# Row numbers of an expert layer's result buffer in another order, and a quarter of its last combination on two other engines

## What was changed

Two things are changed. First, row (s, p) of the results now has the number 32 p + s: `ids` is filled accordingly, and the view of `choice_rows` that the loads use is turned, so that the four rows of a partition in a chunk are one piece of 2 KB. Second, of every chunk's four sequences VectorE combines the first three, all first choices ahead of all second choices. For the fourth ScalarE multiplies both choices in place by their weights, and GpSimd adds them to `x_all` one after the other. The stores wait for both engines.

```diff
@@ -234,7 +234,10 @@
-        fin_step, fin_done = sem("fin_step"), sem("fin_done")
+        gates_done = sem("gates_done")
+        first_added, fin_done = sem("first_added"), sem("fin_done")
+        pool_first_added, pool_fin_done = sem("pool_first_added"), sem("pool_fin_done")
+        scaled = sem("scaled")
@@ -377,13 +380,14 @@
-            yv = y_dram[0:K * T, :].rearrange("(c b p) d -> c p b d", c=K, p=P)
+            yv = y_dram[0:K * T, :].rearrange("(c p b) d -> c p b d", c=K, p=P)
             for k in range(NC):
                 for c in range(K):
                     sp.dma_start(yc[:, c, CH * k:CH * k + CH, :], yv[c, :, CH * k:CH * k + CH, :]).then_inc(yc_loaded[k], 16)
             ov = out.rearrange("b s d -> s b d")
             for k in range(NC):
-                sp.wait_ge(fin_done, CH * (k + 1))
+                sp.wait_ge(fin_done, (CH - 1) * (k + 1))
+                sp.wait_ge(pool_fin_done, k + 1)
                 sp.dma_start(ov[:, CH * k:CH * k + CH, :], xa[:, CH * k:CH * k + CH, :]).then_inc(stored, 16)
@@ -392,7 +396,7 @@
-            nc.gpsimd.iota(ids[:, :, :], [[P, B], [T, 2]], base=0, channel_multiplier=1)
+            nc.gpsimd.iota(ids[:, :, :], [[1, B], [T, 2]], base=0, channel_multiplier=B)
@@ -461,6 +465,14 @@
+            for k in range(NC):
+                s = CH * k + CH - 1
+                for c in range(K):
+                    pool.wait_ge(scaled, K * k + c + 1)
+                    wait(pool, pool_first_added, c * (k + 1))
+                    nc.gpsimd.tensor_tensor(x_all[:, cols(s)], x_all[:, cols(s)], yc[:, c, s, :],
+                                            ALU.add).then_inc(pool_fin_done if c else pool_first_added, 1)
@@ -525,6 +537,13 @@
+            act.wait_ge(gates_done, 1)
+            for k in range(NC):
+                s = CH * k + CH - 1
+                act.wait_ge(yc_loaded[k], 16 * K)
+                for c in range(K):
+                    nc.scalar.activation(yc[:, c, s, :], yc[:, c, s, :], ACT.Copy, scale=gw[:, c, s:s + 1]).then_inc(scaled, 1)
@@ -848,16 +867,20 @@
-            link(V.tensor_tensor(gw[:, 1, :], gw[:, 0, :], texp[:, :, 1], ALU.mult))
+            V.tensor_tensor(gw[:, 1, :], gw[:, 0, :], texp[:, :, 1], ALU.mult).then_inc(gates_done, 1)
+            dve.wait_ge(gates_done, 1)
             for k in range(NC):
                 dve.wait_ge(yc_loaded[k], 16 * K)
-                for s in range(CH * k, CH * k + CH):
-                    xv = x_all[:, s * D:s * D + D]
-                    V.scalar_tensor_tensor(out=xv, in0=yc[:, 0, s, :], scalar=gw[:, 0, s:s + 1], in1=xv, op0=ALU.mult, op1=ALU.add).then_inc(fin_step, 1)
-                    dve.wait_ge(fin_step, s + 1)
-                    V.scalar_tensor_tensor(out=xv, in0=yc[:, 1, s, :], scalar=gw[:, 1, s:s + 1], in1=xv, op0=ALU.mult, op1=ALU.add).then_inc(fin_done, 1)
+                mine = range(CH * k, CH * k + CH - 1)
+                for s in mine:
+                    V.scalar_tensor_tensor(out=x_all[:, cols(s)], in0=yc[:, 0, s, :], scalar=gw[:, 0, s:s + 1], in1=x_all[:, cols(s)],
+                                           op0=ALU.mult, op1=ALU.add).then_inc(first_added, 1)
+                for u, s in enumerate(mine):
+                    dve.wait_ge(first_added, (CH - 1) * k + u + 1)
+                    V.scalar_tensor_tensor(out=x_all[:, cols(s)], in0=yc[:, 1, s, :], scalar=gw[:, 1, s:s + 1], in1=x_all[:, cols(s)],
+                                           op0=ALU.mult, op1=ALU.add).then_inc(fin_done, 1)
```

## The computation

```python
x = x + tanh(g_xattn[0]) * xattn(ctx, ctx, layernorm(x), w_out, b_out)
x = x + tanh(g_ffn[0]) * ffn(layernorm(x), Wg, W1, b1, W2, b2)
...
# in ffn, for the 4096 rows: the experts idx1, idx2 of a row, its place in each, the weights w1, w2
h = gelu(einsum('ecd,edf->ecf', xe, W1) + b1[:, None, :])
ye = einsum('ecf,efd->ecd', h, W2) + b2[:, None, :]
out = ye[idx1, pos1] * (w1 * keep1)[:, None] + ye[idx2, pos2] * (w2 * keep2)[:, None]
```

## Baseline

| | |
|---|---|
| Median of 3 runs | 435.59 us (433.55 to 436.42) |
| The profiled execution | 435.74 us, of which the span is 433.9 us |
| TensorE busy | 321.6 us, 74% of the span |
| VectorE (DVE) busy | 280.0 us, 65% |
| ScalarE (ACT) busy | 215.5 us, 50% |
| GpSimd (POOL) busy | 214.1 us, 49% |
| Read and written in DRAM | 18.02 and 15.83 MB |

### Profiler output for the unedited kernel

One profiled execution on the slowest core, in us unless ns is written; L12 is line 12 of the kernel. 1 busy time (PEld: TensorE's weight loads), 2 busy tenths in 40 slices (PEclk: granted clock), 3 DMA queues, 4 the chain that ended last, 5 costly groups with the idle time before them and its releaser, 6 DMA issues.

```text
span 433.9 us, 13799 instructions
## 1 busy us (share of the span) xinstructions
PE 321.6 (74%) x4010; PEld 258.0 (59%) x4011; DVE 280.0 (65%) x1104; ACT 215.5 (50%) x644; POOL 214.1 (49%) x352
## 2 busy tenths in 40 slices
PE   1488987877887787787640299999999999999100
PEld 0245655555554554555430299999999998999000
DVE  4758987787788778766567135555554554454397
ACT  1368865666666656664410164555555554555000
POOL 4323456756666675655575044555555545555100
PEclk9999999999999999999965599999999999999655
DMA  6943322211211210000011212112222221121494
GB/s 170 303 123 100 100 87 76 75 45 68 76 61 53 74 50 17 26 27 20 30 38 53 75 50 61 56 61 60 61 64 60 58 67 52 58 61 32 121 326 133
DMA packets 46476, 33.91 MB, mean 78 GB/s; under 512 B 5046, under 2 KB 41304, under 8 KB 46432
## 3 DMA queue, kind: packets, MB, share of 16 engines
q1 hardware_dynamic: 41504, 24.65, 20.1%
q0 software_dynamic: 4352, 8.43, 5.6%
q10 hardware_dynamic: 576, 0.26, 0.2%
HBM read 18.02 MB, written 15.83 MB: 78 GB/s over the span
## 4 chain that ended last, share of the span: by engine, by line
PE 33%; issue 21%; POOL 15%; DVE 7%; ACT 6%; DMA 5%; SPq 2%; DVEq 1%; another core or an unknown queue 1%; POOLq 0%; ACTq 0%
PE main_scores L648 14%; PE main_scores L662 13%; POOL expert_rows L422 8%; DMA choice_rows<-y_s,dest 2%; DVE x_all L860 2%; ACT probs L501 2%; POOL rstd L449 2%; ACT qT L494 2%; DVE x_all L858 2%; PE max_scores L639 2%; POOL rstd L442 1%; POOL values L438 1%; POOL x_all L429 1%; DMA yc<-choice_rows 1%; PE main_scores L581 1%
## 5 line engine op out<-in xcount | busy, mean ns | idle before, releaser
L462 POOL DMA_INDIRECT choice_rows<-y_s,dest x72 | 80.4, 1116 | 89.9 <-DVE y_s L840 65.5
L519 ACT ACTIVATE hT<-main_scores,ex_cur 128x128 f32<-128x128 f32 x288 | 82.1, 368 | 77.1 <-PE main_scores L648 66.2
L718 DVE TENSOR_REDUCE negmax<-max_scores 128x8 bf16<-128x1024 f32 x64 | 77.9, 1217 | 33.5 <-remote 19.8
L501 ACT ACTIVATE probs<-main_scores 128x1024 f32<-128x1024 f32 x64 | 62.0, 1021 | 45.3 <-issue 42.8
L648 PE MATMUL main_scores<-xtT,ex_cur 128*128 128x128 f32 x576 | 81.8, 286 | 3.0 <-DVE xtT L835 1.9
L662 PE MATMUL main_scores<-w_sb,hT 128*128 x576 | 80.3, 282 | 0.4 <-ACT hT L519 0.4
L648 PEld LDWEIGHTS main_scores<-xtT,ex_cur 128*128 128x128 f32 x576 | 71.4, 195 | 9.3 <-issue 3.9
L422 POOL DMA_INDIRECT expert_rows<-xrow,slot_i x64 | 64.2, 1003 | 16.8 <-issue 16.1
L662 PEld LDWEIGHTS main_scores<-w_sb,hT 128*128 128x128 f32 x576 | 69.8, 191 | 1.8 <-issue 0.6
L830 DVE COPY ex_cur<-ex_sb 128x644 f32 x72 | 35.8, 497 | 51.0 <-issue 45.5
L622 PE MATMUL mixed<-probs,values 128*32 128x128 f32 x1024 | 43.8, 281 | 1.6 <-issue 0.2
(11 more groups left out here) (130 smaller groups left out, 480.7 us busy)
## 6 DMA issues: line engine op xcount, KB each, us to landing
xt<-expert_rows SPq DMA_DIRECT2D x72, 64.5 KB
choice_rows<-zeros SPq DMA_DIRECT2D x16, 256.0 KB
yc<-choice_rows SPq DMA_DIRECT2D x16, 256.0 KB, 4.7
ex_sb<-in_L_ffn_W_dram SPq DMA_DIRECT2D x4, 512.0 KB, 4.7
w_sb<-in_L_ffn_W_dram SPq DMA_DIRECT2D x4, 512.0 KB, 4.4
out_dram<-x_all SPq DMA_DIRECT2D x8, 256.0 KB, 3.4
x_all<-in_x_dram SPq DMA_DIRECT2D x5, 384.0 KB, 6.4
ctx_all<-in_ctx_dram SPq DMA_DIRECT2D x5, 384.0 KB, 6.6
```

What stands on the lines that cost most here:

```text
L462: nc.gpsimd.indirect_dma_start(y_dram, bass.IndirectOffsetOnAxis(ap=dest[:, v, :], axis=0), y_s[:, v, :], None, bounds_check=last_row, oob ...
L501: nc.scalar.activation(probs[:, b % 2, 2 * g:2 * g + 2, :].rearrange("p g k -> p (g k)"), E_ALL[:, 1024 * g:1024 * g + 1024], ACT.Exp, sca ...
L519: last = nc.scalar.activation(hT[:, v % 2, c, :], H_BANK[v % 2][:, c * P:c * P + P], ACT.Gelu, bias=ex_cur[:, v, FF + D + c:FF + D + c + 1])
L718: V.tensor_reduce(negmax[:, m % 3, 2 * h:2 * h + 2, 0:J], S_ALL[:, :].rearrange("p (g j k) -> p g j k", g=2, j=J), AX.X, ALU.max, negate=T ...
```

## On the chip

Faster: a run takes 1.1% less time than it did.

The changed kernel takes 430.06 us (median of 6 runs, 428.48 to 431.72), the kernel before 435.70 in the runs beside it: ratio 0.9894, 95% interval 0.9866 to 0.9922. The prediction was 429.8, the range 427.2 to 434.8. Two more sets of runs gave 0.9901 (0.9877 to 0.9924) and 0.9911 (0.9884 to 0.9939). The profiled execution took 430.78 us with a span of 428.9.

The account below looks back on a forecast made before the run. VectorE's combinations were taken to bound the last stretch: first landing 409.7 + steps 13.0 + holds 2.6 + tail 2.7 = span 428.0 against 433.9, so 429.8 us in time; range 427.2 to 434.8.

Parts of the forecast that it names:

- VectorE's steps: Last stretch: 48 combinations, none needing the one just before, at 0.27 us each, 13.0 us where 64 took 21.2.
- The holds: Last stretch: each of GpSimd's 16 adds delays VectorE by 0.16 us, 2.6 us in all.
- No interference: Rival, last stretch: GpSimd's adds hide wholly, the transfers set the end; 428.1 us, at most 430.4; chance 0.18.
- full exclusion: Rival, last stretch: each add stops VectorE for its whole 0.46 us, 7.4 in all; time 434.6; chance 0.20.
- The loads' start: First loads of `yc`: with 2 KB pieces they land 0.25 us earlier, at 409.7.
- The price per chunk: Loads of `yc`: a chunk of 0.52 MB takes 1.62 us as now, 1.33 at best.
- The tail: End of the program: the span ends 2.7 us behind VectorE's last combination, as before.
- The start of the stretch: First load of `yc`, issued at 406.23 in the old profile; the forecast's times build on that profile.
- The floor of the transfers: Last loads and stores: transfers alone end between 426.3 and 428.6, leaving 5 to 7.5 us to win.
- The scatter rival: Expert tiles' 72 indirect stores: spread rows cost 0.2 us each, 14.4 in all, 444.2; slow memory cases' chance 0.05.

Follow-up runs that it names:

- Only the order: The changed kernel, new row numbers included, but VectorE combines all four sequences of a chunk and ScalarE and GpSimd do nothing; ratio 0.9912 to the kernel before.

## Looking back

### Why the prediction was right, point by point

The time came out 0.3 us from the forecast, by terms that were off in both directions. Against the sum's own terms, in the profile of the changed kernel:

- *VectorE's steps.* 13.0 predicted, 12.7 measured (47 x 0.263 and a last length of 0.34). Right. "Only the order", which keeps the independent steps and gives up the other engines' share, has the same time within the noise.
- *The holds.* 2.6 predicted from L741's 0.16; 3.5 measured, 16 steps of 0.20 to 0.28 over. Right in kind, in number and in the engine, 0.9 too small. The prediction took 0.16 from a row and had no reason why it was less than the add's 0.46; the runs give one. "No interference" is excluded. Of "full exclusion" the price is excluded (7.4 us), but not the mechanism: add and combination do exclude each other, and this costs 0.20 and not 0.46 since the next combination starts 0.07 us after the add's end, only 0.20 later than it would have.
- *The loads' start.* Predicted 3.5 us after the first issue (409.7 less 406.23), 0.25 sooner than before; measured 4.0. Wrong: the step that took the rate per busy share for the rate of the first loads failed. With pieces of 2 KB the first chunk lands at 3.4 to 4.1 us in all twelve profiles, around the 3.6 and 3.7 of the two with 512 B. What comes sooner in all twelve is the last chunk, by 0.6 to 2.2 us; the second lands at 5.4 to 6.7, against 6.0 and 6.7. The price per chunk, put between 1.33 and 1.62, came out at 1.50 in this profile.
- *The tail.* 2.7 taken over, 3.2 measured. The prediction let GpSimd cost nothing on the path and had no term for its closing drain, 0.5 us here and 1.1 in another profile.
- *The start of the stretch.* The first load was issued 0.73 us earlier than before. Over all profiles this moment lies between 404.1 and 406.4, with old numbers (406.2, 404.1) as with new ones: chance from execution to execution, in the stages ahead.

The sum of the errors, -0.3 + 0.9 + 0.5 + 0.5 - 0.7 = +0.9, is the span's 428.9 against 428.0. That the median agrees to 0.3 us is partly luck: the errors nearly cancel, an early start of the stretch that the kernel has no part in is among them, the profiled execution is 0.7 us over the median, and the runs of this kernel spread over 3 us.

- *The floor of the transfers* was put between 426.3 and 428.6, 20.1 to 22.4 us from the first load; 20.8 was measured without the adds. Right. In the changed kernel it doesn't bind: its last stores land 1.6 us apart.
- *The scatter rival*: VectorE's copy of `dest` waited 9.1 us over 21 times instead of 8.7 over 22, and with the new numbers alone the time stood still. Excluded.

### What to carry to other kernels

Count the gap behind a dependent instruction before moving work to another engine: writing the same instructions so that none needs the one before it gave here as much as the order and two more engines together. An add on GpSimd beside two-input instructions on VectorE gives back most of what it takes over, so price it at what it holds (0.20 of the 0.26 us that it saves), not at its own length; the hold runs to 0.07 us past the GpSimd instruction's end, so a longer one costs more. And before giving GpSimd the last work of a program, look for its closing drain: it needs to be over before the last store lands, so GpSimd's last instruction has to end some 7 us ahead of that landing.

### What the runs showed of the hardware

- GpSimd's closing drain ends 7.10 to 7.12 us after the end of its last instruction, be it a memset, a copy, an add or an indirect store, in all fourteen profiles. Where that came after the last store's landing (six profiles), the span ended 0.9 to 2.7 us after the landing; in the others it ended 0.40 after it.
- A VectorE combination of two SBUF tiles and a 128x128 float32 add or copy on GpSimd exclude each other: the held combination ends 0.14 to 0.15 us after the GpSimd instruction and the next starts 0.06 to 0.07 after it, at all 16 adds and all 16 copies. The hold is 0.20 us by an add, 0.03 by a copy. The add in turn grows from 0.46 to 0.58, the copy from 0.29 to 0.43; a memset stays at 0.20.
- Loads in pieces of 2 KB lying 16 KB apart kept the DMA engines busy for 1.03 to 1.08 of the time, those of 512 B for 1.08 to 1.14. They landed 1.29 to 1.51 us a chunk of 0.52 MB from the second chunk on, those of 512 B 1.54 and 1.58: the rate per busy share (366 against 299) promised 18% less time, and the three profiles of the changed kernel gave 2 to 10%.
